# Delta rule stage: tail products dealt into the next group's squarings on off-diagonal tiles, 16 slots a pair

### What is the reference?

```
K, V: 64 x 64 for each head and step;  A = strictly lower part of (beta * K K^T), nilpotent
U = (I + A)^-1 (beta * V)  =  (1 - A)(1 + A^2)(1 + A^4)(1 + A^8) (1 + A^16 + A^32 + A^48) (beta * V)
Z = (masked K Q^T products) applied to U of the first system
```

### What was edited?

The 28 entries of a pair become 16 slots. In a slot, TensorE does the head (l, k) of group G and the tail (m = l, k) of group G - 1 block by block in one run of instructions, with one set of waits. The tails move from the diagonal quarters to the off-diagonal ones. For this the tail's sum is taken in another form: P = A^16 u (a copy), half = u + A^16 P with a second copy of A^16 in the other half of the partitions (`crossed`, one more ScalarE copy a group and k), and the result is half + A^16 half, read in two instructions of 64 partitions. The Gram products of both row tiles (g = 0 and 1) are issued alternately into both banks, three times instead of six. The level 0 operands are double-buffered by pair. The keys are prepared kind by kind in the order 1, 2, 0: GpSimd multiplies each kind by itself. The values are taken by VectorE straight from the projection's bank and no longer copied by ScalarE first. ScalarE copies the preparation's products ahead of the head's, and no longer after it. The diff, cut to its core:

```diff
-        first = [[st.sb(f"B{k}{g}", [128, 4, 3, FD]) for g in range(2)] for k in range(2)]
+        first = [[st.sb(f"B{q}{k}", [128, 8, 3, FD]) for k in range(2)] for q in range(2)]
         later = [[st.sb(f"B{k}l{x}", [128, 4, 3, FD]) for x in range(3)] for k in range(2)]
-        level = lambda k, g, l: first[k][g] if l == 0 else later[k][(1, 0, 1, 2)[l - 1]]
+        level = lambda k, G, l: first[G // 2 % 2][k][:, 4 * (G % 2):4 * (G % 2) + 4] if l == 0 else later[k][(1, 0, 1, 2)[l - 1]][:]
         P = [st.sb(f"P{k}", [128, 4, FD]) for k in range(2)]
+        half = [st.sb(f"half{k}", [128, 4, FD]) for k in range(2)]
+        crossed = [st.sb(f"crossed{k}", [128, 4, FD]) for k in range(2)]
...
+        NS = 2 * SQ
+        PAIR = 2 * NS
+        KIND = (1, 2, 0, 3, 4)
+        PROJ_AT = {0: 0, 1: 1, 2: 2, 3: 3, 5: 4}
+        TURN_AT = {7: 0, 8: 1, 9: 2}
+        GRAM_AT = {10: 0, 12: 1, 14: 2}
+        PROJ_READ = {1: 0, 2: 1, 3: 2}
+        TURN_READ = {8: 0, 9: 1, 10: 2}
+        MAX_AT = {2: 0, 3: 1, 4: 2}
+        EXP_AT = {3: 0, 4: 1, 5: 2}
+        VAL_AT = {4: 0, 6: 1}
+        SUM_AT = {5: 0, 6: 1, 7: 2}
 
         def entries(pairs):
 
             order = []
             for G in range(2 * pairs):
-                for x in range(SQ):
+                for l in range(SQ):
                     for k in range(2):
-                        order.append((G // 2, 14 * (G % 2) + len(order) % 14, ("head", G, x, k)))
-                        if x < TL:
-                            order.append((G // 2, 14 * (G % 2) + len(order) % 14, ("tail", G - 1, x, k) if G else None))
-            for x in range(TL):
-                for k in range(2):
-                    order.append((pairs, 28, ("tail", 2 * pairs - 1, x, k)))
-            return order
+                        order.append((G // 2, NS * (G % 2) + 2 * l + k, (G, l, k)))
+            return order + [(pairs, PAIR, (2 * pairs, x, k)) for x in range(TL) for k in range(2)]
...
+                    def head_part(G, l, k, a):
+                        now = level(k, G, l)
+                        more = slice(1, 3) if l < SQ - 1 else slice(2, 3)
+                        for h in HALF:
+                            mm(pM[k][h, a, more.start - 1:2, :], now[h, a, 0, :], now[h, a, more, :])
+                        for x, h in enumerate(HALF):
+                            ins = mm(pS[k][HALF[1 - x], a, :], now[h, a, 1, :], now[h, a, 0, :])
+                        return ins
+
+                    def tail_part(G, m, k, a):
+                        now = level(k, G, SQ)
+                        for x, h in enumerate(HALF):
+                            o = HALF[1 - x]
+                            if m == 0:
+                                ins = mm(pT[k][o, a, :], now[h, a, 0, :], now[h, a, 2, :])
+                            elif m == 1:
+                                ins = mm(pT[k][o, a, :], crossed[k][h, a, :], P[k][h, a, :])
+                            else:
+                                ins = mm(pT[k][o, a, :], now[h, a, 0, :], half[k][h, a, :])
+                        return ins
+
+                    def job_of(G, l, k, head, tail):
+                        if head:
+                            head_ready(G, l, k)
+                        if tail:
+                            tail_ready(G - 1, l, k)
                         for a in range(4):
-                            for h in HALF:
-                                ins = mm(pT[k][h, a, :], now[h, a, 0, :], P[k][h, a, :] if m else now[h, a, 2, :])
-                        ins.then_inc(s_T[k], 1)
+                            if head:
+                                squared = head_part(G, l, k, a)
+                                if a == 3:
+                                    squared.then_inc(s_S[k], 1)
+                            if tail:
+                                applied = tail_part(G - 1, l, k, a)
+                                if a == 3:
+                                    applied.then_inc(s_T[k], 1)
 
...
+                            G, l, k = job
+                            job_of(G, l, k, n < PAIR, l < TL and G > 0)
+                            if n < PAIR and l == SQ - 1 and k == 0 and G:
                                 outer(G - 1)
...
-                            g, kind = divmod(j, 3)
+                            if j:
+                                pe.wait_ge(s_m, NM * p + 4 * j)
+                            else:
+                                pe.wait_ge(s_e, NE * p + 6)
                             for a in range(4):
-                                hd = 2 * a + g
-                                for h in HALF:
-                                    ins = mm(gp[(NG_ * p + 8 + j) % 2][h, a * FD:(a + 1) * FD], kt((1, 2, 1)[kind], hd)[:, h], kt((1, 2, 0)[kind], hd)[:, h])
-                            ins.then_inc(s_g, 1)
+                                for g in range(2):
+                                    for h in HALF:
+                                        ins = mm(gp[g][h, a * FD:(a + 1) * FD], kt((1, 2, 1)[j], 2 * a + g)[:, h], kt((1, 2, 0)[j], 2 * a + g)[:, h])
+                                    if a == 3:
+                                        ins.then_inc(s_g, 1)
...
+                            else:
+                                ins = nc.scalar.activation(crossed[k][:], pS[k][:, 0:4, :], ACT.Copy)
...
                         for j in range(3):
                             pool.wait_ge(s_mx, 3 * p + j + 1)
-                            nc.gpsimd.tensor_tensor(third(j), third(j), mx[:, rows_of(j)].unsqueeze(2).to_broadcast([128, FH, FD]), ALU.subtract).then_inc(s_sh, 1)
-                        pool.wait_ge(s_sm, p + 1)
-                        nc.gpsimd.tensor_tensor(qk, qk, sm[:].unsqueeze(2).to_broadcast([128, 3 * FH, FD]), ALU.mult).then_inc(s_k, 1)
+                            nc.gpsimd.tensor_tensor(third(j), third(j), wide_by(j, mx), ALU.subtract).then_inc(s_sh, 1)
+                        for j in range(3):
+                            pool.wait_ge(s_sm, 3 * p + j + 1)
+                            nc.gpsimd.tensor_tensor(third(j), third(j), wide_by(j, sm), ALU.mult).then_inc(s_k, 1)
...
+                        if m == 0:
+                            V.tensor_copy(P[k][:], pT[k][:, 0:4, :]).then_inc(s_dt[k], 1)
+                        elif m == 1:
+                            V.tensor_tensor(half[k][:], u, pT[k][:, 0:4, :], ALU.add).then_inc(s_dt[k], 1)
+                        else:
+                            if k and j:
+                                dve.wait_ge(s_out, 128 * j)
+                            o = Uf[:, :, g, :] if k else P[k][:]
+                            for x, h in enumerate(HALF):
+                                ins = V.tensor_tensor(o[h], half[k][h], pT[k][HALF[1 - x], 0:4, :], ALU.add)
+                            ins.then_inc(s_dt[k], 1)
...
+                            dve.wait_ge(s_g, NG_ * p + 4 + vk)
                             dve.wait_ge(s_be, p + 1)
-                            if solves:
-                                dve.wait_ge(s_dv[vk], SQ * (2 * p + vg) + 1)
-                            vv = QK[:, 3 + vk, :].rearrange("p (a g d) -> p g a d", a=4, g=2)[:, vg]
-                            be = sb_[p % 2][:, :, vk].rearrange("p (a g) -> p g a", g=2)[:, vg].unsqueeze(2)
-                            V.tensor_tensor(level(vk, vg, 0)[:, :, 2, :], vv, be.to_broadcast([128, 4, FD]),
+                            V.tensor_tensor(first[made][vk][:].rearrange("p (g a) m d -> p g a m d", g=2)[:, :, :, 2, :],
+                                            gp[(3 + vk) % 2][:].rearrange("p (a g d) -> p g a d", a=4, g=2),
+                                            sb_[p % 2][:, :, vk].rearrange("p (a g) -> p g a", g=2).unsqueeze(3).to_broadcast([128, 2, 4, FD]),
                                             ALU.mult).then_inc(s_v, 1)
...
+                            own(V.tensor_reduce(sm[:, r], third(j), AX.X, ALU.add))
+                            if KIND[j] == 0:
+                                V.reciprocal(sm[:, r], sm[:, r]).then_inc(s_sm, 1)
                             else:
-                                V.tensor_tensor(az[(p + (solves > 0)) % 2][gg][:], G, bc(2), ALU.mult).then_inc(s_m, 1)
+                                own(V.reciprocal(sm[:, r], sm[:, r]))
+                                V.tensor_tensor(sm[:, r], sm[:, r], sb_[p % 2][:, :, KIND[j] - 1], ALU.mult).then_inc(s_sm, 1)
+                        if n in GRAM_AT:
+                            kind = GRAM_AT[n]
+                            for g in range(2):
+                                dve.wait_ge(s_g, NG_ * p + 9 + 2 * kind + g)
+                                G = gp[g][:, 0:4 * FD].rearrange("p (a s) -> p a s", a=4)
+                                bc = lambda m: half_mask[m][:, None, :].to_broadcast([128, 4, FD])
+                                if kind < 2:
+                                    for m in range(2):
```

(113 more changed lines are left out.)

32 lines of the change are left out of this document (8 added, 24 removed).

### What does the profiler show before the change?

The page is one execution under the profiler, slowest core; times in us unless marked ns, Lnnn a source line. Parts: engine busy times, 40 slices in busy tenths (PEclk is TensorE's granted clock), DMA queues, the critical chain, the costliest instruction groups (busy, mean ns, idle before and its releaser), DMA issues. The chain is left out here.

```text
span 16468.2 us, 559399 instructions
## 1 busy us (share of the span) xinstructions
PE 12675.2 (77%) x241670; PEld 9928.3 (60%) x241671; DVE 9799.6 (60%) x25450; ACT 6771.5 (41%) x17683; POOL 2666.7 (16%) x1779
## 2 busy tenths in 40 slices
PE   5615687787574799898998978889888885868887
PEld 4503475665353577777777756677666674745554
DVE  6561247776514466666666657777777745437885
ACT  3100125564111466666666643333333331336652
POOL 0018600100384111111111111111111100000001
PEclk9555558887776899999999978898888896968986
DMA  0412321103333111111111122222222254158873
GB/s 22 113 25 45 72 46 39 36 21 84 78 53 77 51 28 25 27 27 27 28 26 26 29 44 50 52 52 53 53 52 55 51 138 113 38 171 253 249 187 76
DMA packets 1829091, 1109.23 MB, mean 67 GB/s; under 512 B 1097198, under 2 KB 1751441, under 8 KB 1808657
## 3 DMA queue, kind: packets, MB, share of 16 engines
q1 hardware_dynamic: 1599239, 1015.52, 24.8%
q0 software_dynamic: 227328, 57.19, 2.4%
HBM read 585.55 MB, written 484.53 MB: 65 GB/s over the span
## 5 line engine op out<-in xcount | busy, mean ns | idle before, releaser
L2966 PE MATMUL recur_acc<-recur_R,recur_E 128*32 128x128 f32 x49152 | 1571.7, 280 | 47.6 <-POOL recur_R L2886 27.8
L2966 PEld LDWEIGHTS recur_acc<-recur_R,recur_E 128*32 128x32 f32 x49152 | 1349.8, 112 | 109.5 <-issue 63.0
L2502 ACT ACTIVATE delta_B1l<-delta_pS 64x256 f32<-64x256 f32 x1968 | 743.6, 378 | 708.7 <-PE delta_pS L2402 683.2
L2502 ACT ACTIVATE delta_B0l<-delta_pS 64x256 f32<-64x256 f32 x1968 | 743.4, 378 | 623.5 <-PE delta_pS L2402 602.3
L3027 DVE TENSOR_TENSOR recur_pr<-recur_K,recur_e 124x64 f32<-124x64 f32 (+31 forms) x1024 | 750.8, 733 | 217.8 <-ACT recur_e L2908 173.5
L2537 POOL TENSOR_TENSOR delta_QK<-delta_QK,delta_mx 128x512 f32<-128x512 f32 x369 | 379.7, 1043 | 3040.5 <-DVE delta_mx L2590 3040.5
L2975 PE MATMUL recur_acc<-recur_U,recur_W 8*32 8x64 f32 (+1 forms) x32768 | 785.5, 244 | 102.7 <-ACT recur_W L2895 95.5
L2975 PEld LDWEIGHTS recur_acc<-recur_U,recur_W 8*32 8x32 f32 (+1 forms) x32768 | 597.4, 123 | 355.7 <-ACT recur_W L2895 346.7
L2895 ACT ACTIVATE recur_W<-recur_wT 8x128 f32<-8x128 f32 (+15 forms) x1024 | 278.1, 272 | 1290.9 <-PE recur_wT L2948 1274.3
L2908 ACT ACTIVATE recur_e<-recur_H,recur_mx 124x64 f32<-124x64 f32 x1008 | 350.8, 348 | 1054.0 <-DVE recur_mx L3054 1053.7
L3053 DVE SCALAR_TENSOR_TENSOR recur_H<-recur_acc,recur_rm,recur_H 124x64 f32<-124x64 f32 (+1 forms) x1536 | 435.7, 284 | 545.4 <-PE recur_acc L2975 504.9
(11 more groups left out here) (629 smaller groups left out, 34004.0 us busy)
## 6 DMA issues: line engine op xcount, KB each, us to landing
scr<-rel_BD SPq DMA_DIRECT2D x128, 1288.0 KB
rel_sc<-scr SPq DMA_DIRECT2D x128, 861.0 KB
xnT<-ln_xT SPq DMA_DIRECT2D x64, 492.0 KB, 3.0
kr<-delta_QK SPq DMA_DIRECT2D x492, 64.0 KB, 2.2
ur<-delta_Uf SPq DMA_DIRECT2D x492, 64.0 KB, 2.2
zz<-delta_Z SPq DMA_DIRECT2D x492, 64.0 KB, 2.2
recur_K<-kr SPq DMA_DIRECT2D x64, 448.0 KB
recur_H<-zz SPq DMA_DIRECT2D x64, 448.0 KB
```

The lines of the kernel that those rows point to most:

```text
L2502: ins = nc.scalar.activation(new[h, :, 0, :], pS[k][HALF[1 - x], 0:4, :], ACT.Copy)
L2966: nc.tensor.matmul(acc[a][32 * q:32 * q + 32, 0:2 * FD].rearrange("p (w d) -> p w d", w=2), E[a][:, EQ * q + 32 * j:EQ * q + 32 * j + 32], ...
```

### What were the times without the change?

| what | value |
|---|---|
| time, median of 3 runs | 16476.14 us (16465.18 to 16483.12) |
| span of the profiled execution | 16468.2 us, mean granted clock 0.828 |
| TensorE busy (PE) | 12675.2 us, 77% |
| VectorE busy (DVE) | 9799.6 us, 60% |
| ScalarE busy (ACT) | 6771.5 us, 41% |
| GpSimd busy (POOL) | 2666.7 us, 16% |
| first and last start of the level 0 products (`delta_pM<-delta_B`) | 5499.2 and 9669.8 us |

### What was expected?

ScalarE was taken to bound each pair at near 23.6 us; with 15 to 20% of waits 28.5 us, 5.5 us less, times 123 pairs about 675 us, giving 15800 us, 8 times in 10 between 15500 and 16200.

### What happened to the run time?

Change in run time: +0.46%.

The changed kernel takes 16535.58 us (median of 4 runs, 16521.52 to 16541.40) against 16470.66 us for the kernel before in the same comparison: ratio 1.0046, 95% interval 1.0032 to 1.0060. It is slower by about 65 us. The forecast was 15800 us.

What follows compares the result with a forecast made beforehand.

Steps and rivals of the forecast that it cites:

- a quarter of its activity away: TensorE's stream per pair: packed tails take off 5.4 us, fewer Gram products 1.3 us, from 31.13 to near 24 us.
- strongest way to the other side: Slots: head and tail wait for each other's inputs, VectorE reads more; 35 us a pair, 16600 us; slower 0.07.
- ScalarE sets the pace: Each pair, with TensorE near 24 us: ScalarE's copies and exponents become the limit, staying near 23.6 us.
- The tails fit into the idle quarters: Wide heads leave off-diagonal quarters idle half the time; 12 tails a pair at 0.45 us hide there, saving 5.4 us.
- The sum: Whole pair: ScalarE's work plus 15 to 20% of waits, 28.5 us instead of 34, 5.5 us less.

### Why was the prediction wrong?

It said 15800 us, faster with a chance of 0.90, and the kernel took 16535.6 us, slower by 65 us. With head and tail of level 0 issued apart again, and useless products in the gap that then remains, it took 16269.8 us, less than the kernel before. So the first two points below, which these edits mend, are the reason that it became slower at all; they are 266 us of the 736 us between forecast and measurement. Point by point:

- **The main cause of the loss: TensorE is starved at the start of each group of heads and then works at half clock.** The step that failed here was silent: all of TensorE's durations were taken at the granted clock of 1.00 that the kernel before had, while the forecast itself took a quarter of its activity away (31 us of a pair to 24). Measured, the stage's clock fell from 0.99 to 0.89; in one pair of 35.4 us TensorE had the clock at 0.50, 1.2 GHz, for 10.2 us, behind gaps of 2.14, 1.05 and 1.23 us in which it waited for the scaled keys (GpSimd's last step of the softmax) and for the Z copy (VectorE's read of the bank that the next tail writes). With eight useless products a pair put into these gaps the clock was 0.98 and the kernel 16372.6 us, 163 us faster. This agrees with the Trainium skill, "TensorE: Matmul & The Clock Gate", Part 1, by which the throttled clock is the default and activity releases it, at two levels only; its section "A second HAM failure mode: psum-queue depth-cycling" tells of short idles between groups of matmuls that make the clock swing between the two, as the rows do here.
- **Joining head and tail was taken as free of waits of its own.** A level 0 head waits, in both kernels, for its operands, which are there long before, and for the last level of the same k to be copied out of its banks. The first tail needs that too, and, for k = 0, one thing more: the Z copy, VectorE's last piece of work for the group before it. In the old order the head was issued ahead of this wait and filled the time. Joined with the tail, it stands behind it. With head and tail of level 0 issued apart again, and nothing else changed, the kernel took 16335.2 us, 200 us faster (the low clock behind this wait went with it, so these 200 us and the 163 above overlap), and the wait for the Z copy fell from 208.4 to 20.9 us in 3.6 ms. The prediction had this only as its strongest way to the other side (head and tail wait for each other's inputs, VectorE reads more, the softmax chain has only 7 slots; 35 us a pair, 16600 us), with 0.07 for a slower kernel. These are the waits that came, and 34.7 us a pair and 16535.6 us are close to it; the clock, which made them dearer, was not in it, so a part of that closeness is luck.
- **"ScalarE sets the pace" was wrong.** In the slots with a projection TensorE sets it: 1.09 us for the packed head and tail and 1.06 us for the projection, back to back, while ScalarE sits idle 0.47 us in each. ScalarE's own work came out near the forecast, 22.8 us a pair for 23.6. In the slots of the sums (8005.6 to 8014.1 us) and of the masks (8020.7 to 8027.8 us) VectorE is busy without a gap. Its mean share of 65% in the stage hid this. Moving two products of 0.68 us behind the sums on VectorE, the same work, alone gave 57 us.
- **The tails fit into the idle quarters: this step held.** The term was 12 tails at 0.45 us, 5.4 us a pair. Where a slot holds a head and a tail and nothing else, the kernel before took 1.34 us from one head to the next and the changed one 0.93 (medians); with a projection behind them 2.54 and 2.15. That is about 0.4 us a tail, close to 5 us a pair.
- **The sum.** Forecast was a pair of 28.5 us, with TensorE busy for 24 and idle for 4.5. Measured were 34.7 us, 27.8 busy and 6.9 idle. Of the 3.8 us of busy time too much about 2.4 are the half clock: with the eight useless products in the gaps TensorE's own products took 25.4 us a pair. The other 1.4 us are work that the 24 us left out, and which part of it is not known. The 2.4 us of idle time too much are the waits. With head and tail of level 0 issued apart and four useless products a pair in the remaining gap, a pair takes 32.4 us and the kernel 16269.8 us, ratio 0.9884. So of the 5.5 us forecast 1.5 are there once clock and joint wait are mended. TensorE is then busy for 26.4 us with its own products (four of the twelve tails are no longer packed) and for 2.0 with the useless ones, and idle for 4.0: against the forecast about 2.4 us more work and 1.5 us more time without any. What would mend these waits was not tried.
- Starting the transposes a slot later, in case the softmax chain before them simply had one slot too few, made it worse: 16783.0 us, 247 us more. The two gaps of 2.14 and 1.05 us became one of 3.8 us, and two Gram products, moved next to each other by the same edit, waited for VectorE's masks for a good 1 us a pair. How much is due to each is open.

### What carries over to other kernels?

When two jobs are merged to fill TensorE's idle quarters, ask which of them was ready early and what it was covering: a merged job starts when its latest input is there. Cutting TensorE's work in a stage that ran at full clock can cost the clock, so look at the granted clock microsecond by microsecond, not only at its mean, and at each engine's busy stretches rather than its share. A few useless products in the gaps are a cheap test of what the clock costs, and here they paid even as a change; giving the gap real work that is ready should be the better mend, but was not tried.

### What did the runs show of the hardware?

- The clock fell to 0.50 behind gaps of 1 to 2 us with half-idle time around them (8008 to 8014 us: TensorE busy 0.64, 0.69, 0.00, 0.17, 0.46, 0.50 of each microsecond, no single gap above 2.14 us), and stayed there until 8019.7 us, for 5.7 us of which TensorE was fully busy. A gap alone does not decide it: with head and tail of level 0 issued apart the same gap of 2.14 us left the clock at 1.00 in one pair and was followed by 0.50 in the next two. The kernel before has one gap of 1.17 us in a pair (ahead of 8001.09 us) and kept its clock, 0.99 in the stage.
- Four quarters of TensorE in use at once take 32 narrow f32 records in 0.46 us (8008.50 to 8008.96 us in the kernel before). The 48 records of a packed slot, 16 of them wide, take 0.92 us up to the next packed slot, and 1.09 us where a 128x128 product comes next.
- VectorE took as long for 64 partitions as for 128: 0.42 us for 64x256 and for 128x256, so reading a tail's last sum in two halves doubled its price to 0.85 us.
